# The output projection moved from the end of TensorE's slot to ahead of keys and queries

## The diff under test

In TensorE's list, `project_out` moves from behind `turn_lstm` to between `turn_rnn` and `project_keys`. Nothing else is changed, neither in this list nor in those of the other engines.

```diff
                 turn_rnn(slot)
+                c, h = divmod(slot - OUT, CHUNK)
+                if 0 <= c < CHUNKS and h < 2:
+                    project_out(c, h)
                 u = step_of(slot, KEYS)
                 if u is not None:
                     project_keys(u)
...
                     project_gates(v)
                 if t is not None:
                     turn_lstm(t)
-                c, h = divmod(slot - OUT, CHUNK)
-                if 0 <= c < CHUNKS and h < 2:
-                    project_out(c, h)
                 if slot + 1 < SLOTS:
                     rnn_inputs(slot + 1)
```

## The computation

```python
def reference(x, cond_1024, ...):
    x = x + _L0_cond_ref(x, cond_1024, Wx, Wh, b)      # h = tanh(h @ Wh + x @ Wx + b)
    x = x + _L1_cond_ref(x, cond_1024, WQ, ..., WO)    # attention: keys of t-1, t, t+1 and the relay
    x = x + _L2_cond_ref(x, cond_1024, Wx, Wh, b)      # LSTM
    x = x + _L3_cond_ref(x, cond_1024, Wx, Wh, b)      # h = tanh(h @ Wh + x @ Wx + b)
    return x
# in _L1_cond_ref:
    scores = jnp.einsum('blhd,blhjd->blhj', q, K) / jnp.sqrt(jnp.float32(d))
    alphas = jax.nn.softmax(scores, axis=-1)
    att = jnp.einsum('blhj,blhjd->blhd', alphas, V).reshape(Bx, Lx, nh * d)
    return att @ WO_w + WO_b
```

## Baseline

| | before |
|---|---|
| median of 3 runs | 755.42 us |
| profiled execution | 756.53 us |
| its span | 754.7 us |
| TensorE busy (PE) | 695.3 us, 92% |
| VectorE busy (DVE) | 594.0 us, 79% |
| ScalarE busy (ACT) | 446.9 us, 59% |
| GpSimd busy (POOL) | 419.1 us, 56% |
| chain that ended last | PE 49%, DVE 20%, ACT 12%, issue 9%, DMA 6% |

### Profiler output for the unedited kernel

How to read it: one execution, slowest core, us unless ns; L and a number is a source line. 1 busy time by engine, 2 the same in 40 slices (tenths; PEclk the granted TensorE clock), 3 DMA queues, 4 the chain that set the end, 5 groups by cost and what they waited for, 6 DMA issues and landing times.

```text
span 754.7 us, 12927 instructions
## 1 busy us (share of the span) xinstructions
PE 695.3 (92%) x4222; PEld 476.7 (63%) x4222; DVE 594.0 (79%) x965; ACT 446.9 (59%) x1025; POOL 419.1 (56%) x452
## 2 busy tenths in 40 slices
PE   5797889999999999999999999999999999896985
PEld 3565666667665767666676767666676757573642
DVE  1379998888979898879979798888889798888321
ACT  3334456666657575666666575756666675655562
POOL 0008775665656665566646566556656566556101
PEclk9999999999999999999999999999999999999998
DMA  8533111011102121111112121211111011100000
GB/s 314 194 92 119 29 36 29 22 29 43 43 16 57 28 56 29 36 36 43 43 22 56 22 56 30 55 24 35 43 43 44 18 44 24 43 1 14 16 15 15
DMA packets 21474, 36.10 MB, mean 48 GB/s; under 512 B 3488, under 2 KB 11296, under 8 KB 20768
## 3 DMA queue, kind: packets, MB, share of 16 engines
q1 hardware_dynamic: 21408, 35.27, 17.2%
HBM read 14.29 MB, written 4.19 MB: 24 GB/s over the span
## 4 chain that ended last, share of the span: by engine, by line
PE 49%; DVE 20%; ACT 12%; issue 9%; DMA 6%; POOL 2%; SPq 0%; DVEq 0%; ACTq 0%; POOLq 0%
PE ps_lstm L808 10%; DMA key<-key 6%; DVE weighing L668 5%; PE ps_k L829 5%; PE ps_k L831 4%; DVE score L675 4%; PE ps_k L830 4%; PE ps_rnn L779 4%; PE ps_o L829 3%; PE ps_o L830 3%; PE ps_o L831 3%; PE ps_rnn L786 3%; ACT key L446 3%; ACT gates L427 2%; ACT gate_x L407 2%
## 5 line engine op out<-in xcount | busy, mean ns | idle before, releaser
L308 POOL TENSOR_TENSOR att<-relay_weight,relay_d 128x512 f32<-128x512 f32 x64 | 68.2, 1066 | 116.7 <-DVE relay_weight L635 109.6
L808 PE MATMUL ps_lstm<-lstm_wh,h 128*64 128x512 f32 x512 | 123.0, 601 | 10.0 <-ACT h L436 7.9
L668 DVE TENSOR_TENSOR weighing<-ps_q,key 128x1536 f32<-128x1536 f32 (+1 forms) x84 | 113.7, 1373 | 10.4 <-DMA key<-key 6.2
L313 POOL TENSOR_TENSOR weighing<-weighing 128x512 f32<-128x512 f32 x64 | 86.0, 1344 | 56.4 <-DVE weighing L647 56.4
L647 DVE TENSOR_TENSOR weighing<-ps_w,key 128x1536 f32<-128x1536 f32 (+1 forms) x84 | 113.4, 1369 | 1.1
L675 DVE TENSOR_REDUCE score<-weighing 128x24 f32<-128x1536 f32 x64 | 112.2, 1753 | 2.2
L407 ACT ACTIVATE gate_x<-ps_k 64x512 f32<-64x512 f32 x128 | 75.9, 593 | 54.7 <-PE ps_k L831 53.9
L318 POOL TENSOR_TENSOR att<-weighing 128x512 f32<-128x512 f32 x64 | 83.9, 1311 | 9.5 <-POOL weighing L315 0.4
L315 POOL TENSOR_TENSOR weighing<-weighing,att 128x512 f32<-128x512 f32 x64 | 82.3, 1285 | 0.0
L358 ACT ACTIVATE rows<-ps_rnn 128x256 f32<-128x256 f32 (+1 forms) x80 | 27.1, 339 | 87.6 <-PE ps_rnn L786 87.3
L292 POOL TENSOR_TENSOR xd<-X,cond 128x256 f32<-128x256 f32 x32 | 23.6, 738 | 96.1 <-DVE X L613 96.1
(11 more groups left out here) (110 smaller groups left out, 1670.5 us busy)
## 6 DMA issues: line engine op xcount, KB each, us to landing
key<-key SPq DMA_DIRECT2D x128, 128.0 KB, 2.2
out<-X SPq DMA_DIRECT2D x16, 256.0 KB, 2.5
X<-x_in SPq DMA_DIRECT2D x10, 256.0 KB, 3.0
rnn_w<-rnn_in SPq DMA_DIRECT2D x2, 512.0 KB, 5.7
key<-wk_in SPq DMA_DIRECT2D x1, 1024.0 KB, 7.0
weighing<-wq_in SPq DMA_DIRECT2D x1, 1024.0 KB, 10.7
lstm_wh<-wv_in SPq DMA_DIRECT2D x1, 1024.0 KB, 13.6
X<-x_in SPq DMA_DIRECT2D x1, 1024.0 KB, 15.6
```

The lines of the kernel that those rows point to most:

```text
L313: nc.gpsimd.tensor_tensor(mix[:, 0], mix[:, 0], mix[:, 1], ALU.add).then_inc(mix_pair, 1)
L668: last = nc.vector.tensor_tensor(prod[:, j:j + n], ps_q[:].unsqueeze(1).broadcast_to([P, n, HALF]), key[:, h, a:a + n], ALU.mult)
L808: last = nc.tensor.matmul(ps_lstm[half * N:(half + 1) * N], h2[:, k], lstm_wh[:, k, half], start=False, stop=(k == KT - 1), skip_group_che ...
```

## Measured

The kernel now needs 6.7% more time.

The kernel with the projection ahead of keys and queries takes 808.58 us (median of 4 runs, 806.90 to 809.39) against 756.63 us before in the same comparison (4 runs, 754.97 to 758.65): a ratio of 1.0675, 95% interval 1.0654 to 1.0696, slower. The profiled execution took 806.9 us with a span of 805.1 us, 50.4 us more than before.

A forecast was written before the change was run, and what follows sets the result against it. It took the kernel as bound by TensorE together with a loop through ScalarE, key copies and VectorE. Added delays of 2.9 us per group, about 13 groups, less slack, made about 35 us: 790 us, range 768 to 806.

The forecast's parts named there:

- late keys of the second projecting slot: Second projecting slot, steady part: keys have only 0.3 us of slack, so VectorE's products come about 2.5 us later.
- the sum: Steady part: 2.9 us for each group, about 13 groups with all stages, less some slack, about 35 us.
- The chain through ScalarE's split and seeds: Third slot of a group: ScalarE's late split delays query seed and LSTM gates some 2.5 us; TensorE waits.
- uncovered LSTM state: Two more slots per group: loads wait about 0.6 us each for the LSTM state, partly hidden, counted as 0.4 us.
- The first slot's exchange of waits: First projecting slot: loses the seeded-bank wait, 0.36 us each, gains one of like size for the attention's low half.
- The rival forecast: VectorE and ScalarE absorb the later keys, the earlier projection fills the seeded-bank wait, time 749 us; faster given 5%.

## Looking back

### Why the prediction was right in direction and too small

The slots run in groups of four, and the projection stands in the first two of each; a period is the time of one group, 41.91 us in the kernel before. The main cause of the 50.4 us is the place of keys and queries in TensorE's list: with the projection ahead of them they come 2.8 us late in two slots of four, and VectorE's products, which need the keys through ScalarE's copy and a DMA of some 2 us, come late with them. With the projection just behind keys and queries the kernel took 760.83 us instead of 808.58, and the kernel before beside it 757.28.

- **Slower, by the late keys of the second projecting slot: right.** The prediction had this slot's products of queries and keys 2.5 us late, since the keys had only 0.3 us to spare; measured from the slot's first LSTM operation they came 2.81 us later, and the next slot's LSTM work 2.24 us later. With only the second half of each chunk moved ahead the period grew by 2.28 us, with only the first half by 0.40. That VectorE soaks up the late keys of the first slot, on which the sum relied without saying so, held as well.
- **The chain through ScalarE's split and seeds: right.** The split of the attention's sum now waits 22.1 us in 10 groups, and TensorE then waits 0.47 us at the queries and 0.98 us at the gate inputs of the third slot.
- **0.4 us in each group for the uncovered LSTM state: not settled, and not refuted.** The loads' waits came, 36 of 0.6 us in 400 us where 18 had been. With the projection behind keys and queries, where the cover is missing just the same, the period was 41.96 us against 41.91 before, so this isn't the main cause. But that kernel had also lost a wait of TensorE for the seeded bank of the gate inputs, 0.36 us in each group before. So the state cost between 0.05 us and, if all of that wait was won, 0.41 us in each group. Either is less than the 1.3 us by which the loads' waits grew in a group.
- **The first slot's exchange of waits: about right.** The projection in the first slot gave up TensorE's wait for the bank that ScalarE seeds for the gate inputs and took on one for the attention's low half, which VectorE makes. The new wait is 0.37 us in each group (3.7 us in 10), as large as the old one had been (0.36 us). The seeded bank's wait came back in the third slot at about 1 us, as part of the delay above.
- **The sum, 2.9 us for each of about 13 groups and nothing for the start: the step that failed.** A period grew by 2.60 us, so twelve steady periods made 31.2 us, near the predicted 35. But the first groups, which the sum didn't price, made 16.6 us more: 9.9 up to the first addition of the attention and 6.7 up to the second. There VectorE is behind: TensorE stood still 4.40 and 3.33 us in front of the projection for the attention's low half, with the keys locked in behind it, and then 4.42 us (2.20 before) at the queries, behind the late sum of the attention, and each time it came back at the lower clock. With only the first chunk's two projections put back at the end of their slots the kernel took 793.92 us, and 12.7 of the 16.6 us were gone. The end added 2.6 us; with the projection behind keys and queries the end grew by as much (114.5 to 117.1 us), so that isn't the late keys. Between the last two additions, 30.56 us apart before and 33.60 and 33.90 us in these two kernels, TensorE's matmuls waited for the LSTM state 1.8 us before and 3.8 and 4.9 us in them, and the granted clock was 0.95 instead of 1.00. That points at the uncovered state; no run isolates it.
- **The rival forecast, 749 us, with the later keys absorbed: wrong in the second slot, right in the first but for 0.40 us.** The spare time of VectorE lies behind the first projecting slot only.

### What to carry to other kernels

In a pipeline with fixed lists, a block moved ahead in one engine's list delays everything that it passes; ask for each passed result how long its way to the next user is, and what time to spare stands at the end of that way. Price the first rounds by themselves, from their own rows: where a later engine is still behind, a block that waits for it holds up also what that engine needs next. And don't price a wait by its length in the list: here 48 us of waits cost 13 us in one kernel and 10 us of the same waits went with 38 us in another.

### What the runs showed of the hardware

The granted clock fell to the lower of its two levels inside a kernel that keeps TensorE 88% busy: after an idle stretch of 4.40 us matmuls followed at 0.50 of the full clock for 2.95 us, after one of 3.33 us at 0.54 for 3.70 us, and after one of 4.42 us at 0.50 for 5.00 us. From 140 to 700 us, where TensorE's single waits stayed at 1.1 us or below, it was full (1.00 in each of the stretches 140 to 300, 300 to 500 and 500 to 700 us).

The length of one wait did not decide it. In the kernel before, a wait of 2.75 us was followed by 4.10 us at 0.60; with the projection between keys and queries, TensorE stood still 3.02 and 3.06 us near the start, and the clock was 1.00 in the 5.30 us behind each.
